# Pass 2 of a two-layer graph network: fewer dense groups, and its first gathers taken early from a partial table

**Trace summary.** One profiled execution on the slowest core, in us unless ns is written; L12 is line 12 of the kernel. 1 busy time (PEld: TensorE's weight loads), 2 busy tenths in 40 slices (PEclk: granted clock), 3 DMA queues, 4 the chain that ended last, 5 costly groups with the idle time before them and its releaser, 6 DMA issues.

```text
span 1642.9 us, 31556 instructions
## 1 busy us (share of the span) xinstructions
PE 1440.6 (88%) x11180; PEld 1276.3 (78%) x11181; DVE 1142.2 (70%) x3201; ACT 559.5 (34%) x985; POOL 1181.1 (72%) x1257
## 2 busy tenths in 40 slices
PE   3526999999999999999999888899999999999996
PEld 2425877887878787878777777799998989888986
DVE  5314988888988898899888887444654556545553
ACT  1113545454545454555544443112111111202120
POOL 7777777777777777777777770677777777777771
PEclk9767999999999999999999998999999999999998
DMA  3423444444444444444444443454544535353531
GB/s 106 122 68 114 128 130 120 118 131 123 128 115 134 116 135 116 132 116 134 117 118 131 115 116 114 127 171 126 168 139 130 164 104 169 100 175 104 188 122 32
DMA packets 80039, 205.95 MB, mean 125 GB/s; under 512 B 39325, under 2 KB 40893, under 8 KB 76703
## 3 DMA queue, kind: packets, MB, share of 16 engines
q1 hardware_dynamic: 28688, 127.68, 20.5%
q0 software_dynamic: 39808, 61.22, 18.0%
q10 hardware_dynamic: 11376, 14.90, 3.1%
HBM read 139.91 MB, written 63.80 MB: 124 GB/s over the span
## 4 chain that ended last, share of the span: by engine, by line
DVE 36%; PE 25%; DVEq 13%; POOL 10%; issue 10%; DMA 2%; another core or an unknown queue 2%; ACT 1%; ACTq 0%; POOLq 0%
POOL rows L430 10%; DVE shared L1137 8%; PE ps_bt L642 6%; PE ps_win L730 4%; DVE logit L1126 3%; DVE shared L1133 3%; PE ps_xt L645 3%; DVE edges L1102 3%; DVEq L1125 3%; PE ps_hid L645 2%; DVEq L1049 2%; PE ps_hid L546 2%; DVE prod L1123 2%; DVEq L1100 2%
## 5 line engine op out<-in xcount | busy, mean ns | idle before, releaser
L430 POOL DMA_INDIRECT rows<-in_x_nat,idx x782 | 742.1, 949 | 242.2 <-issue 237.1
L430 POOL DMA_INDIRECT rows<-x1s_table,idx x462 | 437.0, 946 | 187.6 <-issue 140.0
L546 PE MATMUL ps_hid<-w,edges 128*128 128x192 f32 x1568 | 324.5, 330 | 0.0
L546 PEld LDWEIGHTS ps_hid<-w,edges 128*128 128x128 f32 x1568 | 271.6, 194 | 14.4 <-issue 1.5
L1137 DVE TENSOR_TENSOR shared<-cell,ps_fix 128x1200 f32<-128x1200 f32 (+1 forms) x128 | 218.5, 1707 | 0.0
L784 ACT ACTIVATE edges<-ps_hid 128x768 f32<-128x768 f32 x196 | 159.0, 811 | 169.8 <-PE ps_hid L546 169.3
L1281 DVE TENSOR_TENSOR acc<-acc,ps_win 96x80 f32 x98 | 22.9, 234 | 242.8 <-PE ps_win L721 219.0
L493 PE MATMUL ps_win<-hot,edges 128*98 128x80 f32 x1568 | 155.6, 253 | 28.5 <-DVE acc L1051 28.3
L493 PEld LDWEIGHTS ps_win<-hot,edges 128*98 128x98 f32 x1568 | 148.2, 170 | 40.8 <-DVE edges L1102 38.2
L520 PE MATMUL ps_xt<-ident,rows 128*96 128x128 f32 x784 | 109.4, 285 | 73.4 <-ACT shared L824 39.1
L520 PEld LDWEIGHTS ps_xt<-ident,rows 128*96 128x96 f32 x784 | 89.2, 131 | 88.8 <-ACT shared L824 48.3
(11 more groups left out here) (157 smaller groups left out, 2245.2 us busy)
## 6 DMA issues: line engine op xcount, KB each, us to landing
b_table<-shared SPq DMA_DIRECT2D x96, 600.0 KB, 3.4
edges<-b_table SPq DMA_DIRECT2D x12, 2400.0 KB
wide<-b_table SPq DMA_DIRECT2D x12, 2400.0 KB
rows<-in_x_nat,idx POOLq DMA_INDIRECT x782
edges<-in_edge_t ACTq DMA_DIRECT2D x96, 128.0 KB
rows<-x1s_table,idx POOLq DMA_INDIRECT x462
wide<-in_x_t SPq DMA_DIRECT2D x1, 2376.5 KB
out_nodes<-y SPq DMA_DIRECT2D x49, 48.0 KB
```

What stands on the lines that cost most here:

```text
L430: nc.gpsimd.indirect_dma_start(out=rows[slot][:, k, :], out_offset=None, in_=table, in_offset=bass.IndirectOffsetOnAxis(ap=idx[:, TG * g + ...
L546: mm = nc.tensor.matmul(ps_hid[j][:, HC * q:HC * (q + 1)], feat[u][:, P * m:P * (m + 1)], w1[:, :], start=False, stop=(q == 1))
```

**Old kernel.**

- median time: 1642.64 us
- profiled execution, its own time: 1644.77 us
- its span: 1642.9 us
- TensorE busy over the span: 1440.6 us (88%)
- VectorE busy: 1142.2 us (70%)
- ScalarE busy: 559.5 us (34%)
- GpSimd busy: 1181.1 us (72%)
- mean granted TensorE clock: 0.959
- pass 2: from about 1030 us to the end

**Reference program.**

```python
# layer 1, pass 1 over the edges
edge_input = concat([x[src], edge_attr])                       # 100000 x 128
messages = gelu(edge_input @ mW1 + mb1) @ mW2 + mb2
gates = sigmoid(gelu(edge_input @ gW1 + gb1) @ gW2 + gb2)
agg = segment_sum(messages * gates, dst)
update = gelu(concat([x, agg]) @ uW1 + ub1) @ uW2 + ub2
x1 = layernorm(x + layernorm(x + update) * ln_g + ln_b)
# layer 2 (GCN, self loops), pass 2 over the edges
norm = dinv[src] * w * dinv[dst]                               # dinv = rsqrt(degree)
y = segment_sum((x1 @ W)[src] * norm, dst) + dinv**2 * (x1 @ W) + b
out = layernorm(x1 + y)
```

**Change tried.** The first four gathered groups (1, 4, 6, 7) are gathered before `x1s_table` is complete. While pass 1 runs, the sync queue stores the first 43 finished blocks into a second table, `x1s_early`, which has one more block of zeros; an edge whose source lies in blocks 43 to 48 reads a zero row. The part of those edges is added by small dense products over the six late blocks: 72 cells wide per tile, six chunks per group, between turns 1 and 2 ("early part"), and placed in four more columns of `ps_win`.
Two built groups (sites 13 and 26) are no longer dense but gathered: 14 built, 24 stored, 60 gathered, 38 turns. The gathered groups are spread anew, at most two to a turn, and the extra last turn is gone; in the last turn the gathered products stand after the dense ones. The set-up computes `src_low`, `cell` and a clamped index for the four groups too. `chosen`, `crossed` and `node8` move into a shared buffer.

```diff
-FIRST_BUILT = KINDS.index("B")
-NONE_YET = (0, 1)
-ONE_MORE = (12, 22, 32)
 MIXED = NG // ROW * ROW
-DENSE = [g for g in range(MIXED) if g % ROW in STARTS]
-KIND = [KINDS[d % len(KINDS)] for d in range(len(DENSE))]
+SITES = [g for g in range(MIXED) if g % ROW in STARTS]
+LEFT_OUT = (13, 26)
+SITE = [i for i in range(len(SITES)) if i not in LEFT_OUT]
+DENSE = [SITES[i] for i in SITE]
+KIND = [KINDS[i % len(KINDS)] for i in SITE]
 NTURN = len(DENSE)
 BUILT = [d for d in range(NTURN) if KIND[d] == "B"]
 STORED = [d for d in range(NTURN) if KIND[d] == "P"]
-GATHERED = [g for g in range(NG) if g not in DENSE]
-DT = NTURN * TG
+FIRST_BUILT = BUILT[0]
+EARLY = (1, 4, 6, 7)
+NE = len(EARLY)
+DONE_B = 43
+LATE_B = NB - DONE_B
+LATE_C = LATE_B * WD
+GATHERED = list(EARLY) + [g for g in range(NG) if g not in DENSE and g not in EARLY]
+DT0 = len(SITES) * TG
+DT = DT0 + NE * TG
 PAIRS = len(STORED) * TG // 2
...
-    turns, taken = [], 0
-    for q, d in enumerate(DENSE):
-        n = 0 if q in NONE_YET else (2 if KIND[q] == "B" else 1) + (q in ONE_MORE)
-        turns.append(GATHERED[taken:taken + n] + [d])
+    turns, taken, work = [], 0, 0
+    share = [0 if d <= FIRST_BUILT else 2 if KIND[d] == "B" else 1 for d in range(NTURN)]
+    for q, g in enumerate(DENSE):
+        work += share[q]
+        n = min(2, -(-len(GATHERED) * work // sum(share)) - taken)
+        turns.append(GATHERED[taken:taken + n] + [g])
         taken += n
-    turns.append(GATHERED[taken:])
+    assert taken == len(GATHERED)
...
+        early_place = shared[:, 0:TG * LATE_C].rearrange("p (k c) -> p k c", k=TG)
+        SPARE = TG * CELLS
+        early_b = [wide[:, SPARE + LATE_B * TW * i:SPARE + LATE_B * TW * (i + 1)] for i in range(2)]
+        early_rows = edges_1[0:TW, SPARE:SPARE + NE * ND].rearrange("p (e c) -> p e c", e=NE)
+        early_node = edges_1[0:TW, SPARE + NE * ND:SPARE + NE * (ND + W)].rearrange("p (e w) -> p e w", e=NE)
...
+            sp.wait_ge(s_zero, 1)
+            sp.dma_start(x1s_early[DONE_B * P:(DONE_B + 1) * P, :], y[:, 0, :]).then_inc(s_zeroed, 16)
...
+                    b = n // 2 - LAG - 1
+                    if n % 2 == 0 and 0 <= b < DONE_B:
+                        sp.wait_ge(s_xs, b + 1)
+                        sp.dma_start(x1s_early[P * b:P * (b + 1), :], x_nat[:, b, :]).then_inc(s_early, 16)
...
+            def early_gathers(i):
+                for k in range(TG):
+                    nc.gpsimd.indirect_dma_start(
+                        out=rows[slot_of(i)][:, k, :], out_offset=None, in_=x1s_early,
+                        in_offset=bass.IndirectOffsetOnAxis(ap=idx_early[:, TG * i + k:TG * i + k + 1], axis=0)).then_inc(
+                            s_rows2[i % SLOTS], 16)
...
-            pool.wait_ge(s_xt, NG)
             with pool.If(hard < 1):
+                pool.wait_ge(s_zeroed, 16)
+                pool.wait_ge(s_early, 16 * DONE_B)
+                for i in range(NE):
+                    pool.wait_ge(s_xt, NG - SLOTS + i + 1)
+                    early_gathers(i)
+                pool.wait_ge(s_xt, NG)
                 pool.wait_ge(s_xsw, 16 * NB)
                 for i, g in enumerate(GATHERED):
                     if i >= SLOTS:
                         pool.wait_ge(s_acc2, PLACE[GATHERED[i - SLOTS]] + 1)
-                    gathers(g, i % SLOTS, x1s_table, s_rows2)
+                    if i >= NE:
+                        gathers(g, slot_of(i), x1s_table, s_rows2, i % SLOTS)
...
+            def early_cells(e):
+                wait(pe, s_early_out, e - 1)
+                for k in range(TG):
+                    if k % (TG // 2) == 0:
+                        pe.wait_ge(s_early_hot, 2 * e + 2 * k // TG + 1)
+                    c = LATE_C * (k % (TG // 2))
+                    mm = nc.tensor.matmul(ps_pair[e % 2][:, k // (TG // 2), c:c + LATE_C], hot_low[:, k, :], early_place[:, k, :],
+                                          start=True, stop=True)
+                    if k % (TG // 2) == TG // 2 - 1:
+                        mm.then_inc(s_early_cells, 1)
+
+            def early_sums(e):
+                pe.wait_ge(s_early_out, e + 1)
+                if e == 0:
+                    pe.wait_ge(s_rowsumc, FIRST_BUILT + 1)
+                for c in range(LATE_B):
+                    mm = nc.tensor.matmul(ps_bt[0:TW, ND * e:ND * (e + 1)], early_b[e % 2][:, TW * c:TW * (c + 1)],
+                                          x_nat[:, DONE_B + c, :], start=(c == 0), stop=(c == LATE_B - 1))
+                mm.then_inc(s_early_sums, 1)
+
+            def early_placed():
+                pe.wait_ge(s_early_rows, 1)
+                pe.wait_ge(s_early_node, 1)
+                for e in range(NE):
+                    nc.tensor.matmul(ps_win[0:ND, W * (e + 1):W * (e + 2)], early_rows[:, e, :], early_node[:, e, :],
+                                     start=True, stop=True)
+
+            def early_part():
+                early_cells(0)
+                early_cells(1)
+                for e in range(NE):
+                    early_sums(e)
+                    if e + 2 < NE:
+                        early_cells(e + 2)
+                early_placed()
...
-                    if q == NTURN:
-                        turn_over(q - 1)
-                        place_sums(q - 1)
-                        outputs(q - 1)
-                        gathered_of(turn)
-                    elif KIND[q] == "B":
+                    if KIND[q] == "B":
                         dense_cells(q)
                         gathered_of(turn)
                         dense_sums(q, range(0, NB))
+                        if q == FIRST_BUILT:
+                            early_part()
                     elif q == 0:
                         pe.wait_ge(s_xs, NB)
                         dense_sums(0, range(NB - LAST, NB))
@@ -756,10 +839,15 @@
                         dense_sums(q, range(TURN_AFTER, PLACE_AFTER))
                         place_sums(q - 1)
                         dense_sums(q, range(PLACE_AFTER, SUMS_AFTER))
-                        gathered_of(turn)
+                        if q < NTURN - 1:
+                            gathered_of(turn)
                         outputs(q - 1)
                         dense_sums(q, range(SUMS_AFTER, NB))
-                outputs(NTURN)
+                        if q == NTURN - 1:
+                            gathered_of(turn)
+                turn_over(NTURN - 1)
+                place_sums(NTURN - 1)
+                outputs(NTURN - 1)
...
+            def early_part():
+                for e in range(NE):
+                    act.wait_ge(s_early_cells, 2 * e + 2)
+                    wait(act, s_early_sums, e - 1)
+                    for m in range(2):
+                        half = ps_pair[e % 2][:, m, 0:TG // 2 * LATE_C].rearrange("p (k c j) -> p c k j", k=TG // 2, j=WD)
+                        made = early_b[e % 2].rearrange("p (c m k j) -> p c m k j", m=2, k=TG // 2, j=WD)[:, :, m, :, :]
+                        done = nc.scalar.activation(made, half, ACT.Copy)
+                    done.then_inc(s_early_out, 1)
+                act.wait_ge(s_early_sums, NE)
+                nc.scalar.activation(early_rows, ps_bt[0:TW, 0:NE * ND].rearrange("p (e c) -> p e c", e=NE), ACT.Copy).then_inc(s_early_rows, 1)
...
+            for e, g in enumerate(EARLY):
+                mine = slice(TG * g, TG * (g + 1))
+                nc.vector.tensor_tensor(of_early(rel8, e), dst_i[:, mine], of_early(ps_bt, e), ALU.subtract)
+                nc.vector.tensor_scalar(of_early(high8, e), idx[:, mine], 7, None, ALU.logical_shift_right)
+                nc.vector.tensor_scalar(of_early(low8, e), idx[:, mine], P - 1, None, ALU.bitwise_and)
...
+            def early_hots(e, m):
+                ks = range(TG // 2 * m, TG // 2 * (m + 1))
+                if e == 0:
+                    dve.wait_ge(s_cells, TG // 2 * (m + 1))
+                else:
+                    dve.wait_ge(s_early_cells, 2 * (e - 1) + m + 1)
+                t0 = DT0 + TG * e
+                for k in ks:
+                    nc.vector.tensor_scalar(hot_low[:, k, :], places_ps[:, 0:P], src_low[:, t0 + k:t0 + k + 1],
+                                            weight[:, TG * EARLY[e] + k:TG * EARLY[e] + k + 1], ALU.is_equal, ALU.mult)
+                shape = [P, TG // 2, LATE_C]
+                nc.vector.tensor_tensor(early_place[:, ks[0]:ks[-1] + 1, :], cell[:, t0 + ks[0]:t0 + ks[-1] + 1, 1:2].to_broadcast(shape),
+                                        places_ps[:, 0:LATE_C].rearrange("p (o w) -> p o w", o=1).to_broadcast(shape),
+                                        ALU.is_equal).then_inc(s_early_hot, 1)
+
+            def early_nodes():
+                for e, g in enumerate(EARLY):
+                    last = nc.vector.tensor_scalar(early_node[:, e, :], places_ps[0:TW, 0:W], node_of[:, g:g + 1], None, ALU.is_equal)
+                last.then_inc(s_early_node, 1)
...
-                dense2(FIRST_BUILT, 1)
```

(88 more changed lines are left out.)

13 lines of the change are left out of this document (8 added, 5 removed).

**After the run.** Change in run time: +0.68%.

The changed kernel takes 1654.79 us (median of 10 runs, 1653.44 to 1657.46) against 1644.06 us for the kernel before on the same chip: the ratio is 1.0068, 95% interval 1.0058 to 1.0078. It is slower by 0.7%; 1627 us was forecast. Run again on another chip it took 1650.29 us against 1642.30, ratio 1.0044 (1.0029 to 1.0060). So its loss is 0.4 to 0.7%, and medians from different chips are to be compared by their ratio to the kernel before. The profiled execution of the change was a quick one: 1647.77 us, span 1645.9 us.

A forecast was written before the change was run, and what follows sets the result against it. TensorE was taken to set the time, GpSimd saving more: -36 + 5 + 17 - 6 = -20 us, then +3 for waits and about +2 for set-up, leaving -15 to -16 us: 1627 us, range 1615 to 1638.

The forecast's parts named there:

- GpSimd's side: GpSimd in pass 2: 32 early gathers (40 us) fit its 47 us pause; 446 of 462 later gathers remain, 20 us less.
- a blocked slot: GpSimd at the start of pass 2: a late fourth or fifth group can block a slot for some 4 us.
- Less work for two built groups, -36 us and 5 us back: TensorE: two built groups' cell products and sums go, 36 us; as gathered groups they cost up to 2.6 us each.
- The early part at 17 us: TensorE, new small products with copies, sums and placing: an estimated 17 us in which it does little else.
- The end, -6 us: TensorE's separate last turn: with its products put beside the last dense group, about 6 us of waiting and multiplying go.
- The longer set-up, +2 us: VectorE's set-up becomes longer and costs about 2 us.
- +3 us for more waits of TensorE for VectorE: Pass 2: more gathered groups per turn make TensorE wait oftener for VectorE's one-hots, 3 us more.

**Why the prediction was wrong.**

The forecast was 1627 us, a gain of 15 to 16; the kernel came out at 1654.8 us (1650.3 us when run again), slower by 0.4 to 0.7%. The mechanism forecast was a TensorE with less work in pass 2, and that came (from the placing of the first group to the end it is busy for 553.6 us, 567.9 before); but TensorE's new waits were far longer than forecast. The times below are read at marks: each dense group ends in a pair of matmuls that places it in `ps_win`, so the same group can be looked up in every trace.

**The main cause of the loss.** The early groups need small products for the sources in the last six blocks, and these cost more than their own time, and more than all the rest of the change gains. With them left out, and all else of the change kept, the kernel took 1626.9 us, 0.990 of the kernel before. They cost 23 us by the traces (608.4 against 585.7 us from the placing of the first group to the end) and 23 to 28 us by the medians, where the rest of the change gains 15.7 us. 16.6 us of the cost is the block in which TensorE does only this; another 4.7 us come in the next turn, where VectorE first adds the four early columns, TensorE then waits 2.98 us for one-hots and its next 32 matmuls take 4.47 us. None of it was regained later. The products are not the whole of the miss: without them the forecast would have been 17 us less, 1610 us, and the kernel took 1626.9.

**GpSimd's side** was mostly right. The early gathers fitted in its pause of 47 us, which shrank to 5.8 us, and 446 gathers remained. But a blocked slot was put at some 4 us and cost 15.65 us in one piece: the slots filled while TensorE did the small products (without the products GpSimd waited 1.9 us for slots in all, not 21.2). TensorE waited for no gathered rows in the changed kernel, so this did not reach it. Without anything early, and all 60 groups gathered afterwards, the kernel took 1658.5 us and TensorE waited 30.4 us for gathered rows. So without the early gathers leaving out the built groups loses 16 us against the kernel before; net of the products the early gathers bring only 4 to 8 us.

**Less work for two built groups, -36 us and 5 us back.** By the marks, the two places where they stood became 34.5 us shorter. In that are 4.6 us of three gathered groups that went to other turns, and 3.3 us of new waits work against it, so the two groups brought some 33 us: the size was nearly right. With both put back the kernel took 1663.2 us, though, so that the removal is worth only 8 to 13 us in time (15.4 us by the traces), since 13.9 us of TensorE's idle time come with it.

**The early part at 17 us** was right for its own block (17.1 us against the kernel before), not for what it does to the next turn.

**The end, -6 us**, was -8.1 us by the marks, but 5.24 us of this were products of two gathered groups that are now done in earlier turns. **The longer set-up, +2 us**, did not show: the first group was placed 4.2 us earlier in one trace of the change and 1.3 us earlier in the other.

**The step that failed: +3 us for more waits of TensorE for VectorE.** Up to the placing of the last dense group TensorE was idle for 18.9 us in the kernel before and for 43.9 us in the changed one, 25 us more in place of 3. Only 2.5 us of this are in the block of the small products. Without the products the idle time was 35.8 us, still 16.9 us more than before; with the products kept and the two built groups put back it was 30.0 us. So most of the new waits came with the new order of the turns, the largest part with the removal of the two groups. The stretches from which no dense group was taken out grew by 6.1 + 11.2 + 5.3 + 12.4 - 2.3 = 32.7 us; 19.2 us of it are idle time, 7.9 us gathered products (two new groups, and five that moved in from the places that shrank), 5.6 us other busy time. What the traces show in there and at the two places:

- Two output parts came due in one turn, because group 2 was moved behind the early four. TensorE waited 5.96 us for VectorE to read the first part out, then ran at half clock (granted clock 0.51).
- Three stored groups follow each other where a built one was taken out between them. A load of stored cells took 10.6 us from issue to use here (1418.80 to 1429.37 us), and for the third group it is issued after a stored turn of some 12 us, not after a built one of some 20. The output rows ahead of it on the sync queue, which a built turn leaves time for, were then not ready, so the load went out late. TensorE waited 3.9 and 1.8 us for the third groups' cells. With the load put ahead of the output rows these waits vanished, the trace was 4.0 us shorter and the kernel took 1645.4 us; two traces of the unchanged kernel differ by as much.
- Waits for one-hots rose from 14.6 to 23.3 us, when the 4.45 us of the last turn before are left out; 2.98 us of them are the turn behind the small products.

The prediction read each engine's load as a sum. A TensorE that is 97% busy, as in the kernel before, leaves that sum true only while in nearly every turn the helpers finish behind it. It named no check of which outputs and loads the new order would bring together.

The small waits don't add up as losses. With the second output part moved a turn later, group 12, the sixth dense one, came 8.4 us sooner, and all of it was gone by the last dense group, 94; the kernel took 1651.2 us. With the gathered groups given to other turns it took 1648.1 us, and the waits for one-hots were 25.8 us, not less. Load order and spread together gave 1648.6 us, no better than the load order alone. That these waits together are the rest of the missing gain is a reading of the traces; how they divide is not settled.

**The clock.** In the stretch from 1126 to 1133 us of the changed kernel, behind the wait of 5.96 us, the granted clock was 0.51, the lower of the two levels (1.2 GHz), and 34 matmuls took 5.41 us in place of 3.07. This is what the Trainium skill describes in "TensorE: Matmul & The Clock Gate", section "HAM oscillation — how this bites in real kernels": a wait for data between bursts sends the clock down, and the next burst starts cold. The trace agrees: this wait cost 6.0 us and 2.3 us more in the matmuls behind it. The 3 us of the prediction held nothing for such slower matmuls.

**What to carry to other kernels.**

Where work is filled into an idle stretch of one engine at the price of small extra work on the busiest one, price the extra with what it delays: 17 us of small dependent products cost 23, since VectorE, the helper engine, came late to the turn after. When an order of turns is changed, write down for each new turn what its in-order queues must do (outputs due, loads, one-hots), as a sum per engine does not show two of them falling together. And cure waits with a look at the same landmark later in the trace: a wait of 6 us that is taken away may be back one turn on.

**What was not expected of the hardware.**

One unchanged kernel gave two traces whose pass 2, from the first to the last placed group, took 595.5 and 599.7 us, and medians of 1654.8 and 1650.3 us on two chips on which the kernel before took 1644.1 and 1642.3. The second trace had no more idle time than the first; its busy time from the first placed group to the end was 558.7 against 553.6 us. Differences of 2 to 5 us between edits are at the edge of what such runs can tell. The cost of one gather on GpSimd did not change by the load on the others: 944 to 951 ns busy and 0.30 us of issue, with the table in either place and with or without the early part.
